# A two-layer recurrent and expert kernel: an own order of head steps for each engine, and two normalisations moved to ScalarE

**Profiler page.** How to read it: one execution, slowest core, us unless ns; L and a number is a source line. 1 busy time by engine, 2 the same in 40 slices (tenths; PEclk the granted TensorE clock), 3 DMA queues, 4 the chain that set the end, 5 groups by cost and what they waited for, 6 DMA issues and landing times. The chain is left out here.

```text
span 904.7 us, 8892 instructions
## 1 busy us (share of the span) xinstructions
PE 738.9 (82%) x2160; PEld 392.1 (43%) x2160; DVE 631.9 (70%) x1013; ACT 506.3 (56%) x755; POOL 527.0 (58%) x420
## 2 busy tenths in 40 slices
PE   2747987899789967868799769898778896888996
PEld 1324554455445543434444335453344442344443
DVE  4399559936984765357776578766669676778884
ACT  2734544455446535676646557557557456656661
POOL 0086526534661563208856658866659765659894
PEclk9988988998899989989999999999889999999999
DMA  9275465443734583267735467747456655648881
GB/s 269 74 214 153 124 221 144 137 140 98 181 97 132 153 227 90 76 155 185 200 106 150 123 161 182 190 124 175 119 146 179 183 143 124 152 125 214 203 192 34
DMA packets 90515, 137.86 MB, mean 152 GB/s; under 512 B 7896, under 2 KB 29088, under 8 KB 90464
## 3 DMA queue, kind: packets, MB, share of 16 engines
q1 hardware_dynamic: 90464, 137.30, 57.1%
HBM read 133.73 MB, written 3.54 MB: 152 GB/s over the span
## 5 line engine op out<-in xcount | busy, mean ns | idle before, releaser
L659 DVE TENSOR_TENSOR_SCAN state<-decay,bank 128x512 f32<-128x512 f32 x192 | 233.7, 1217 | 11.7 <-ACT decay L1204 1.0
L1413 PE MATMUL bank<-XH,wh 128*128 128x512 f32 x256 | 170.9, 667 | 26.7 <-ACT sg L1253 12.8
L1529 PE MATMUL bank<-xw,wu 128*128 128x512 f32 x256 | 141.5, 635 | 57.1 <-DVE hid L775 56.8
L923 POOL TENSOR_TENSOR product<-state,CB 128x512 f32<-128x512 f32 x96 | 122.4, 1275 | 86.4 <-DVE state L659 84.6
L1217 ACT ACTIVATE hid<-bank,early 128x512 f32<-128x512 f32 x128 | 86.9, 684 | 132.7 <-PE bank L1470 124.5
L652 DVE TENSOR_TENSOR bank<-bank,CB 128x512 f32<-128x512 f32 x192 | 133.5, 695 | 27.9 <-DMA CB<-crow 20.7
L1470 PE MATMUL bank<-hid,wd 128*128 128x512 f32 x256 | 143.6, 644 | 0.0
L1204 ACT ACTIVATE decay<-delta,negA 128x510 f32<-128x510 f32 x192 | 126.9, 710 | 10.0 <-DVE delta L639 7.3
L1538 PE MATMUL bank<-hid,wd 128*128 128x512 f32 x256 | 132.2, 599 | 0.0
L925 POOL TENSOR_TENSOR product<-product 128x512 f32<-128x512 f32 x96 | 123.6, 1288 | 7.5
L1253 ACT ACTIVATE sg<-bank 128x512 f32<-128x512 f32 x128 | 74.3, 597 | 89.2 <-PE bank L1415 81.0
(11 more groups left out here) (166 smaller groups left out, 922.3 us busy)
## 6 DMA issues: line engine op xcount, KB each, us to landing
CB<-crow SPq DMA_DIRECT2D x256, 256.0 KB, 5.1
CB<-crow SPq DMA_DIRECT2D x64, 512.0 KB, 5.4
cwb<-cwrow SPq DMA_DIRECT2D x64, 256.0 KB, 5.6
wu<-W_dram SPq DMA_DIRECT2D x8, 256.0 KB, 5.9
wd<-W_dram SPq DMA_DIRECT2D x8, 256.0 KB, 5.9
wu<-Wu_dram SPq DMA_DIRECT2D x8, 256.0 KB, 5.6
xw<-Wg_dram SPq DMA_DIRECT2D x8, 256.0 KB, 4.1
wd<-Wd_dram SPq DMA_DIRECT2D x8, 256.0 KB, 4.3
```

Of the source, the lines that this page charges most:

```text
L659: v.tensor_tensor_scan(state[:, c % RING, :], decay[:, PLACE[c], :], drive, 0.0, ALU.mult, ALU.add).then_inc(state_ready.sem, 1)
L923: p.tensor_tensor(addend, state[:, c % RING, :], cs, ALU.mult).then_inc(state_used.sem, 1)
L1413: t.matmul(dst, wh[:, e, ws], XH[:, :], start=True, stop=False)
L1529: t.matmul(bank[UP_BANK][:, :], wu[:, e, 128 * f:128 * f + 128], xw[:, e % 2, :], start=True, stop=True).then_inc(up_ps.sem, 1)
```

**Starting point.**

| | before |
|---|---|
| median of 3 runs | 908.33 us (901.88 to 913.71) |
| the profiled execution's own time | 906.77 us |
| its span | 904.7 us |
| PE busy | 738.9 us (82%) |
| DVE busy | 631.9 us (70%) |
| POOL busy | 527.0 us (58%) |
| ACT busy | 506.3 us (56%) |
| mean granted TensorE clock | 0.943 |

**Computes.**

```python
xn = _layernorm(x)
s  = mamba(xn)            # in-projection, conv of 4 taps, silu, scan over 256 tokens with 16 states, layernorm, out-projection
g  = silu(ffn(xn))        # router, argmax over 8 experts, a second layernorm, W1 (128x512), relu, W2, times the gate
x  = x + s * g
xn = _layernorm(x)
s  = heads_mamba(xn)      # 256 inner channels (two tiles of 128), conv of 4 taps, 16 states, silu(z) gate, out-projection
g  = silu(gated_ffn(xn))  # 8 experts, all used: silu(x Wg) * (x Wu), Wd, weighted sum
x  = x + s * g
# in _L0_attn_ref
h = a * h + bx                                     # one step of the scan
delta = jax.nn.softplus(gate @ W_dt.T + b_dt)
# in _L0_ffn_ref
xn = (xt - mu) * jax.lax.rsqrt(var + LN_EPS) * ln_g + ln_b
h = jax.nn.relu(jnp.einsum('te,td,edf->tf', onehot, xn, W1) + b1[idx])
```

**Change tried.** Each engine gets its own table of slots for the head steps (`PE0`, `ACT0`, `DVE0`, `POOL0`, and the same for layer 1). The head begins in slot 1 in place of slot 6, and a step on the engine that takes over a result stands up to a few slots behind the step that makes it. The common tables keep the order of the first pair's head and of the head that leads from layer 0 to layer 1. The two layer-0 normalisations are done by ACT as `scale * x + shift`, where DVE before did subtract and multiply; DVE now forms only the 4 shifts per partition. In layer 1 four head projections (`EXTRA`) go through the two banks of the expert stream and not through the head bank, at the start of experts 3 to 6. The layer-0 tail is spread over slot 27 to slot 3 of the next pair, and its second transpose goes to `Y_BANK`. The gating of the first three pairs in layer 0 moves from slots 4 and 5 to slots 6 and 7, into a tile of its own. The tokens of the next pair but one are loaded from slot 6 or 7 on, where before the next pair's were loaded at a pair's start.

```diff
-HEAD0 = {6: "stat1", 7: "var1", 9: "xn", 10: "stat2", 11: "xnT var2", 12: "xin", 13: "logits xf tap1", 14: "lmax tap2",
-         15: "lexp xfT tap3", 16: "th pick", 17: "xs prob", 18: "onehot", 19: "z", 20: "zx", 22: "dt", 23: "row", 24: "rest",
-         25: "less ln"}
-HEAD1 = {6: "stat1", 7: "var1", 9: "xn", 11: "xnT", 12: "logits", 13: "lmax", 14: "xi0 lexp",
-         16: "xs0 z0 sz0", 17: "row0", 18: "xi1 soft1", 20: "xs1 z1 sz1", 21: "row1 soft2", 22: "dt0 soft3",
-         23: "rest0", 25: "dt1 less0 rest1", 26: "cwT less1", 29: "ln hand xr", 30: "low del0", 31: "dec0"}
+HEAD0 = {1: "stat1", 2: "var1", 4: "xn", 5: "stat2", 7: "xnT var2", 9: "xin", 10: "tap1", 11: "logits tap2",
+         12: "lmax xf tap3", 13: "lexp xfT", 14: "th", 15: "xs pick prob", 16: "z", 17: "zx", 18: "dt", 20: "row",
+         21: "rest", 22: "less", 23: "ln onehot"}
+PE0 = {7: "xnT", 9: "xin", 11: "logits", 13: "xfT", 15: "z", 18: "dt", 20: "row", 22: "onehot"}
+ACT0 = {4: "xn", 8: "xnT", 9: "xf", 10: "xin", 13: "lexp", 14: "xfT th", 19: "dt", 21: "row", 23: "onehot", 24: "ln"}
+DVE0 = {1: "stat1", 2: "var1", 3: "xn", 5: "stat2", 6: "var2", 8: "xf", 11: "tap1", 12: "lmax tap2", 13: "tap3", 14: "prob",
+        15: "pick", 16: "xs", 17: "zx", 22: "rest"}
+POOL0 = {2: "var1", 6: "var2", 23: "less"}
+HEAD1 = {6: "stat1", 7: "var1", 9: "xn", 11: "xnT", 12: "logits", 13: "lmax", 14: "lexp xi0 xs0",
+         16: "row0", 17: "soft1 xi1 xs1", 19: "soft2", 20: "soft3", 21: "cwT", 22: "dt0", 23: "z0 sz0 rest0",
+         24: "row1 less0", 25: "z1 sz1", 26: "dt1", 27: "rest1", 28: "less1", 29: "ln xr", 30: "del0", 31: "dec0"}
+EXTRA = {3: "xi0", 4: "xi1", 5: "z0", 6: "z1"}
+PE1 = {6: "xnT", 8: "logits", 9: "xi0a", 10: "xi0b", 13: "row0 xi1a", 14: "xi1b", 15: "cwT", 17: "dt0", 18: "z0",
+       21: "row1", 22: "z1", 23: "dt1"}
+ACT1 = {5: "xn", 7: "xnT", 10: "lexp", 14: "row0", 17: "cwT", 19: "dt0", 22: "row1", 25: "dt1", 27: "ln", 29: "hand xr",
+        30: "dec0"}
+DVE1 = {1: "stat1", 2: "var1", 4: "xn", 9: "lmax", 11: "soft1", 12: "soft2", 13: "soft3", 21: "rest0", 26: "rest1",
+        29: "del0", 30: "low"}
+POOL1 = {2: "var1", 21: "less0", 27: "less1"}
...
-FINISH_Y0 = CHUNKS1[N - 1] + SUM_LAG1
-TAIL0 = {27: "y", 28: "yn1", 29: "yn2", 30: "yn", 31: "ynT s"}
+FINISH_Y0 = CHUNKS1[N - 1] + SUM_LAG1 + 1
+DVE_TAIL0 = {27: "y", 29: "yn1 yn2", 31: "yn"}
+PE_TAIL0 = {28: "y"}
+DVE_LATE0 = {1: "ynT", 3: "s"}
+PE_LATE0 = {0: "yn", 2: "s"}
...
-FIRST = steps(HEAD0)[:steps(HEAD0).index("onehot") + 1]
-BETWEEN = {0: "z zx", 1: "dt", 2: "row rest", 3: "less ln"}
+FIRST = steps(HEAD0)[:steps(HEAD0).index("z")]
+BETWEEN = {0: "z zx", 1: "dt", 2: "row rest", 3: "less ln onehot"}
...
+STREAM = [item for e in range(E) for item in ([EXTRA[e]] if e in EXTRA else []) + list(range(FT * e, FT * e + FT))]
+def stream_bank(item):
+    return HID_BANK + STREAM.index(item) % HIDS
...
+        def extra_bank(j, name):
+            return bank[HEAD_BANK if first_pair(j) else stream_bank(name)][:, :]
+        def gate_tile(i):
+            return tg if i == PAIRS - 1 else tiles(sg[:, 2, :])
+        def gate_at(i):
+            return 4 if i == PAIRS - 1 else 6
...
@@ VectorE: head and tail
+            def form_shift():
+                v.scalar_tensor_tensor(out=shift[:, :], in0=mv[:, :, 0], scalar=-1.0, in1=rstd[:, :],
+                                       op0=ALU.mult, op1=ALU.mult).then_inc(shift_ready.sem, 1)
                 if name == "xn":
-                    dve.wait_ge(head_ps.sem, head_ps.at0(j, 0))
+                    dve.wait_ge(xf_ready.sem, xf_ready.at0(j, 0))
                     dve.wait_ge(rstd_ready.sem, rstd_ready.at0(j, 1))
-                    normalise(xn, xt, rstd, xn_ready)
+                    form_shift()
...
                 if name == "xf":
+                    dve.wait_ge(xn_ready.sem, xn_ready.at0(j, 1))
                     dve.wait_ge(rstd_ready.sem, rstd_ready.at0(j, 2))
-                    normalise(xf, xn, rstd, xf_ready)
+                    form_shift()
...
-                if head:
-                    for name in now(HEAD0 if head is head0 else HEAD1, u):
+                for name in now(DVE_TAIL0, u):
+                    tail(i, name)
+                if i + 1 < PAIRS and units:
+                    for name in now(DVE0, u):
+                        head0(name, i + 1)
+                elif head:
+                    for name in now(HEAD1, u):
                         head(name, j)
...
@@ ScalarE: head
+            def shifted(dst, src, ready):
+                for k in range(TT):
+                    last = a.activation(dst[:, k, :], src[:, k, :], ACT.Identity, bias=shift[:, k:k + 1], scale=rstd[:, k:k + 1])
+                last.then_inc(ready.sem, 1)
+                if name == "xn":
+                    act.wait_ge(x_in.sem, x_in.at0(j, 16))
+                    act.wait_ge(head_ps.sem, head_ps.at0(j, 0))
+                    act.wait_ge(shift_ready.sem, shift_ready.at0(j, 1))
+                    shifted(xn, xt, xn_ready)
+                if name == "xf":
+                    act.wait_ge(xn_ready.sem, xn_ready.at0(j, 1))
+                    act.wait_ge(shift_ready.sem, shift_ready.at0(j, 2))
+                    shifted(xf, xn, xf_ready)
...
@@ ScalarE: slot of layer 1
                 if u % FT == 0:
-                    silu(i, u)
-                    silu(i, u + 1)
-                    for name in steps_:
-                        if name in ("xs0", "xs1"):
-                            head(name, j)
-                    silu(i, u + 2)
-                    silu(i, u + 3)
-                    for name in steps_:
-                        if name in ("sz0", "sz1"):
-                            head(name, j)
-                    for c in DECAYS1[u // FT]:
+                    if e in EXTRA and i + 1 < PAIRS:
+                        head1({"x": "xs", "z": "sz"}[EXTRA[e][0]] + EXTRA[e][-1], i + 1)
+                    for f in range(FT):
+                        silu(i, u + f)
+                    if u > 0 and late:
+                        late(u)
+                    for c in DECAYS1[e]:
                         form_decay(i, c)
...
@@ TensorE: layer 1
+            def project(j, name, taps):
+                m = int(name[2])
+                dst = extra_bank(j, name[:3])
+                for k in taps:
+                    w_k = w_cv[:, k, :] if k < KC - 1 else w_in1[:, 0:J1 * 128]
+                    ins = t.matmul(by_batch(dst), w_k[:, 128 * m:128 * m + 128], XNP[:, :, k:k + L], start=(k == 0), stop=(k == KC - 1))
+                if KC - 1 in taps:
+                    ins.then_inc(head_ps.sem, 1)
...
                 if u % FT == 0:
-                    gate1(i, u + 2)
-                    gate1(i, u + 3)
+                    for k in range(1 if more and u // FT in EXTRA else 2, FT):
+                        gate1(i, u + k)
                 if u % FT == FT - 1 and u + 1 < UNITS:
-                    gate1(i, u + 1)
-                    gate1(i, u + 2)
+                    for k in range(1 if more and (u + 1) // FT in EXTRA else 2):
+                        gate1(i, u + 1 + k)
...
-                if u == 3:
+                if u == 4:
                     pe.wait_ge(yz_ready.sem, yz_ready.at1(i, J1))
```

More of the change, by code:

```diff
@@ L126, with stream_before @@
 BANK1 = [s for s in steps(HEAD1) if s in "xnT xi0 xi1 logits z0 z1 cwT row0 dt0 row1 dt1".split()]
+STREAM = [item for e in range(E) for item in ([EXTRA[e]] if e in EXTRA else []) + list(range(FT * e, FT * e + FT))]
+assert len(STREAM) % HIDS == 0
+def stream_bank(item):
+    return HID_BANK + STREAM.index(item) % HIDS
+def stream_before(item, extras):
+    items = [k for k in STREAM if extras or isinstance(k, int)]
+    at, bank = STREAM.index(item), stream_bank(item)
+    earlier = [k for k in items if stream_bank(k) == bank and STREAM.index(k) < at]
+    return earlier[-1] if earlier else None
 def freed(k, pair):
@@ L461, in _ @@
                         load_residual(i, 0)
-                    for step in now(HEAD1 if last else HEAD0, u):
+                    for step in now(HEAD1 if last else ACT0, u):
                         if step == "onehot":
@@ L502, in _ @@
                         load_residual(i, 1)
-                    for step in ([] if last else now(HEAD1, u)):
+                    for step in ([] if last else now(ACT1, u)):
                         if step == "cwT":
@@ L810, in slot1 @@
                     finish_y(i, 0)
-                if head:
-                    for name in now(HEAD1, u):
-                        head(name, j)
+                if i + 1 < PAIRS:
+                    for name in now(DVE1, u):
+                        head1(name, i + 1)
             def late1(i, u):
@@ L969, in slot0 @@
                     late(u)
-                if "yn2" in now(TAIL0, u):
+                if "yn2" in now(DVE_TAIL0, u):
                     root(veps_t, rstd_t, tvar_ready.at0(i, 1), tvar_ready, trstd_ready)
-                if head:
```

(32 more changed lines are left out.)

224 lines of the change are left out of this document (126 added, 98 removed).

**After the run.** Change in run time: -5.7%.

The changed kernel takes 855.12 us (median of 4 runs, 851.87 to 860.24) beside 905.98 us for the kernel before, now with 4 runs (901.88 to 913.71). The ratio is 0.9434, with a 95% interval of 0.9352 to 0.9517: 5.7% faster. The forecast was 881 us. The time lies at the very low end of the range, and the gain, 50.9 us, is about twice the forecast 27. Medians here are of all runs of a kernel; ratios and intervals leave out the few runs that fell into a slower state of the chip.

The account below looks back on a forecast made before the run. The prediction took PE as pacing both layers, with gains only from its waits in its in-order queue: 908 - 17 (layer 0) - 10 (layer 1) = 881 us, 8 times in 10 between 855 and 910.

Parts of the forecast that it names:

- PE sets the pace: Both layers: PE is the busiest engine, 88.4 of 105 us in layer 0 and 90.8 of 110 us in layer 1.
- Layer 1, forecast at a sixth of PE's 63.3 us of waits, 10 us: Layer 1: PE's waits, 51.7 us for the product freeing the up bank and 11.6 for the stream's banks, shrink by 10.
- Layer 0, forecast at 17 us from PE's waits for the normalisation, the one-hot choice and the tail: Layer 0 heads and tails: a lead of one or two slots recovers 60% of 28 us of PE's waits, 17 us.
- Normalisations on ACT cost little: Layer 0: moving the normalisations to ACT costs little, as ACT is busy only half of that stretch.
- The way to end slower, extra projections in the stream's banks: Layer 1: twelve extra projections each hold up the expert stream 2 us, losing 24 us, ending at 932 us.

**Why the direction was right and the size was wrong.**

The main cause: the change gained 50.9 us because it moved steps of DVE behind the engines that they wait for. The kernel before with only those moves took 857.99 us, ratio 0.9431, where the change as a whole has 0.9434. They are the rounding step of the softplus in both layers, the sum that finishes y in layer 1, and in layer 0 the tail (the end of the recurrent branch) and the gate, which waits for ACT's tanh. Own tables of head steps for PE, the extra banks, the early start of the head and the normalisations on ACT are not needed for the gain. The other engines moved there only in the steps that go with these: PE in the tail and in layer 1's out-projection, ACT and POOL behind the rounding, POOL and SP behind the gate. In layer 0 the tail's steps on PE were not tried apart from DVE's, so there the cause is shown for the moves together and argued for DVE alone.

**"PE sets the pace."** Right. One layer-1 pair has PE busy 109.5 us of 129.7 before and 107.9 of 117.8 after, so 10.3 of the 11.9 us are its idle time.

**Layer 1, forecast at a sixth of PE's 63.3 us of waits, 10 us.** This is the term that failed: layer 1 got 34.3 us shorter, and 31.8 us of those waits were left (25.1 for the expert's product and 6.7 for the stream's banks), a half gone and not a sixth. The sixth rested on the thought that the single up bank and the scan between two products hold the product back. They do not for half of it: the wait for the product fell from 51.7 to 25.1 us with the bank and the scan as they were. DVE's queue, which runs in order, stood at two kinds of step in one pair (523 to 652 us), 6.9 us at the rounding and 4.2 us at the finish of y, 11.1 us in all, and the pair got 11.9 us shorter:

```profile
DVE sp_e L563 <- ACT sp_u L1087: 6.9, 2, 4.3
DVE xd L781 <- PE bank L1426: 4.2, 2, 2.1
```

The chain shows in the timeline of the kernel before: DVE stands 4.34 us for ACT's softplus chain, makes the expert's product behind it, and PE stands 4.05 us for that product. On the kernel before, moving the rounding alone gave 1.8%, about 16 us, the finish of y alone 0.8%, 7 us, and both 2.75%, 25 us; PE's wait for the product fell over the span from 56.8 to 36.2 us with both. With the rounding put back forward in the changed kernel that wait rose from 27.9 to 43.4 us, though the time, 859.16 us, is not clear of the noise. The forecast read what PE waited for and stopped there; it never asked what DVE, the engine named, was itself waiting for. The row of the rounding stood in the same profile with 33.8 us over the span.

The Trainium skill, Perfetto Trace Analysis, section Optimization Strategy, advises finding the gaps on the limiting engine and what blocks them; here that leads to DVE's product, and the gain appeared only one step further back. The Trainium skill, PSUM — Partial Sum Buffer, section Engine vs sequencer instructions, says that "ScalarE/VectorE/GpSimdE queues are strict FIFO"; the trace agrees, since the scan and the product came after the rounding step that stood 4.34 us.

That stand cost PE more than its length. Behind the 4.05 us the granted clock was 0.50, the 1.2 GHz level, for 3.8 us, and one pair of matmuls took 2.07 us where it took 1.10 us before. That was no term of the sum. Over the span PE's busy time fell from 738.9 to 725.7 us for the same 2,160 matmuls, 13 of the 51.9 us, while the mean granted clock rose from 0.943 to 0.961.

**Layer 0, forecast at 17 us from PE's waits for the normalisation, the one-hot choice and the tail.** It measured 17.7 us, but by another way, so that the size agrees is luck. The forecast took these waits to vanish because the head's steps get a lead. In the kernel before with only tail and gate moved (885.45 us, ratio 0.9686), layer 0 already fell by 14.1 us, and PE's waits for the normalisation and the choice fell from 10.8 to 3.5 and from 5.2 to 2.1 us, though the head stood where it was. Most likely they had been late because DVE had stood earlier, at the gate in front of ACT's tanh: that stand fell from 17.3 to 4.8 us in the same stretch. Not all of it left, as PE's wait for the router's logits grew from 3.0 to 6.7 us. With tail and gate put back into the changed kernel (873.02 us, ratio 0.963), layer 0 gave back 14.1 us. How much of it is the gate and how much the tail stays open (with the gate alone back 861.72 us, ratio 0.948, interval 0.9427 to 0.9534). The softplus rounding of layer 0 was moved only together with the other steps, where layer 0 went from 355.3 to 349.1 us. The head's lead may be worth a few us: with one table for all engines in layer 0 the changed kernel took 863.51 us, ratio 0.951, and the intervals overlap.

**Normalisations on ACT cost little.** Right, and they bring nothing: done by DVE again the kernel took 856.31 us, ratio 0.9426.

**The way to end slower, extra projections in the stream's banks.** It did not happen. With the projections back in the head bank the kernel took 850.85 us, ratio 0.9391, within the noise of the changed kernel; so no cost or gain of them shows.

**ACT's stands, a rival that the forecast does not have.** At three steps of layer 1 ACT stood 19 us a pair in front of PE. Moving them one slot later in the kernel before gave 910.07 us, ratio 1.0017; two of the three stands were gone by it, and the third stayed (19.6 us over the span, 20.1 before). So not each wait in an in-order queue counts: here those of DVE did, behind whose product PE waits, and those two of ACT did not.

**What to carry to other kernels.**

When the limiting engine waits for a product of another engine, look next at what that engine's queue stood at just before it made the product; a step that waits for another engine there may belong one or two slots later. A stand on an engine with slack behind it can stay. The reading can be used ahead of a change: with three more steps of DVE moved for such waits, the changed kernel went from 855.12 to 843.28 us (ratio to the kernel before 0.9277, interval 0.9231 to 0.9324), though how much each of the three gave is not shown.

**What the runs showed of the hardware.**

ACT does the moved normalisation slower than DVE did: a 128x128 piece with scale and shift per partition takes 485 ns (median of 16) where DVE's subtract and multiply took 342 ns (median of 16). It cost no time that shows: with DVE doing it again the changed kernel took 856.31 us beside 855.12.

The granted clock of a whole pair rose as PE's stands went away, from 0.90 to 0.94 in a layer-0 pair and from 0.96 to 0.99 in a layer-1 pair, each with two matmul records fewer. Over the span both kernels have 2,160 matmuls, PE busy 738.9 us at a mean granted clock of 0.943 before and 725.7 us at 0.961 after.
